# Two-layer graph kernel: value products of two steps in one block of four quads

### What does this kernel compute?

```python
h = relu(layernorm(x))                                   # x: 3327 x 128
x = x + relu((support @ h) @ weight)                     # support: adjacency + identity, scaled by degrees
h = relu(layernorm(x))
q, k, v = ((h @ W.T).reshape(128, 3327, 8) for W in (Wq, Wk, Wv))
a = einsum('dnh,dmh->dnm', q, k) * 128 ** -0.5 + adj + adj   # 128 planes of 3327 x 3327
a = softmax(a, axis=2)
x = x + einsum('dnm,dmh->dnh', a, v).reshape(3327, 1024) @ Wo.T
```

### Which lines change?

One line differs. The cycle still has 24 steps with one sweep unit, two fills and on average two quads each. The first of every two steps now begins with all four quads (`d`), the second has none.

```diff
@@ -48,7 +48,7 @@
     LEAD = 64
-    ORDER = ("bx0y1",) * 24
+    ORDER = ("dx0y1", "x0y1") * 12
     CYCLE = len(ORDER)
     TURN = sum(step.count("x") for step in ORDER)
     HELD = 12
```

### What does the profiler show before the change?

One profiled execution on the slowest core, in us unless ns is written; L12 is line 12 of the kernel. 1 busy time (PEld: TensorE's weight loads), 2 busy tenths in 40 slices (PEclk: granted clock), 3 DMA queues, 4 the chain that ended last, 5 costly groups with the idle time before them and its releaser, 6 DMA issues. The chain is left out here.

```text
span 1936.7 us, 49733 instructions; the slowest of 8 cores (1924.9 to 1936.7 us)
## 1 busy us (share of the span) xinstructions
PE 1772.3 (92%) x19589; PEld 707.8 (37%) x19589; DVE 1747.2 (90%) x2871; ACT 1648.7 (85%) x3196; POOL 1233.9 (64%) x1862
## 2 busy tenths in 40 slices
PE   4348689999999999999999999999999999999997
PEld 3113123333333343334333333333333433334334
DVE  5876989999999999999999989999999999999913
ACT  3114119999999999999999979999999999999995
POOL 6223857667776777667776757677766777677700
PEclk9558558999999999999999989999999999999999
DMA  9995596444344444444365774443444434444231
GB/s 300 329 332 156 120 158 143 118 126 119 103 128 120 118 123 118 118 123 124 102 144 140 126 149 133 115 123 107 124 127 120 111 112 133 115 120 119 79 99 27
DMA packets 247721, 261.49 MB, mean 135 GB/s; under 512 B 97022, under 2 KB 220535, under 8 KB 243775
## 3 DMA queue, kind: packets, MB, share of 16 engines
q1 hardware_dynamic: 228453, 251.16, 47.0%
q10 hardware_dynamic: 19034, 7.16, 2.2%
HBM read 249.92 MB, written 8.33 MB: 133 GB/s over the span
## 5 line engine op out<-in xcount | busy, mean ns | idle before, releaser
L694 DVE CUSTOM_DVE_ANT_0 swept<-X,adj_row 128x1024 f16<-128x1024 f32 x1248 | 1461.9, 1221 | 45.0 <-PE X L727 37.7
L1152 ACT ACTIVATE prob<-S 128x512 f32<-128x512 f32 x2704 | 1403.3, 594 | 26.4 <-PE S L1229 14.6
L1249 PE MATMUL O<-prob,v_pad 128*32 128x256 f32 x10816 | 866.5, 392 | 19.3 <-ACT o_sb L1180 19.3
L1229 PE MATMUL S<-q_blk,k_res 60*128 60x256 f16 x5408 | 866.1, 274 | 17.5 <-ACT S L1166 6.7
L727 PE MATMUL X<-mk,mq 40*128 40x512 f16 x2496 | 769.8, 395 | 18.4 <-DVE m_part L694 15.2
L653 POOL TENSOR_TENSOR sums<-sums 128x512 f32<-128x512 f32 (+4 forms) x520 | 315.7, 607 | 353.6 <-DVE sums L691 318.8
L727 PEld LDWEIGHTS X<-mk,mq 40*128 40x128 f16 x2496 | 229.1, 94 | 550.7 <-DVE m_part L694 355.4
L655 POOL TENSOR_SCALAR sums<-sums 128x512 f32<-128x512 f32 (+4 forms) x520 | 364.3, 701 | 45.5
L1229 PEld LDWEIGHTS S<-q_blk,k_res 60*128 60x128 f16 x5408 | 308.2, 95 | 140.9 <-ACT prob L1152 97.5
L1249 PEld LDWEIGHTS O<-prob,v_pad 128*32 128x32 f32 x10816 | 213.6, 108 | 310.8 <-issue 283.5
L658 POOL TENSOR_TENSOR sums<-sums 128x512 f32<-128x512 f32 (+3 forms) x416 | 288.9, 695 | 34.8
(11 more groups left out here) (108 smaller groups left out, 473.6 us busy)
## 6 DMA issues: line engine op xcount, KB each, us to landing
adj_key<-in_adj_keys SPq DMA_DIRECT2D x338, 256.0 KB, 4.0
adj_row<-in_adj SPq DMA_DIRECT2D x156, 512.0 KB, 4.1
row<-in_adj_own SPq DMA_DIRECT2D x26, 1664.0 KB, 11.8
adj_end<-in_adj SPq DMA_DIRECT2D x52, 128.0 KB, 2.2
mq<-q_planes SPq DMA_DIRECT2D x49, 64.0 KB
out_planes<-o_sb SPq DMA_DIRECT2D x192, 9.0 KB
q_blk<-q_planes SPq DMA_DIRECT2D x78, 32.0 KB
k_res<-k_planes SPq DMA_DIRECT2D x15, 128.0 KB
```

Of the source, the lines that this page charges most:

```text
L694: nc.vector.tensor_tensor_reduce(out=swept[u % 2][:], in0=X[u % 2][:], in1=adj_row[gi % 3][:].rearrange("p (a b) -> p a b", a=2), scale=1. ...
L1152: nc.scalar.activation(prob[born(j, d // 4) % QR][:, d % 4, :], S[b][:], ACT.Exp, scale=2.0).then_inc(s_e[b], 1)
L1229: done = nc.tensor.matmul(S[b][:, t * QB:(t + 1) * QB], k_res[base:base + KR, d // 2, (2 * s + t) * P:(2 * s + t + 1) * P], q_blk[n % 2][b ...
L1249: done = nc.tensor.matmul(O[32 * d:32 * d + 32, 0:QB], v_pad[:, 2 * s + t, 4 * q + d, :], prob[born(j, q) % QR][:, d, t * QB:(t + 1) * QB] ...
```

### How fast was the old version?

| | |
|---|---|
| median of 3 runs | 1934.93 us (1934.56 to 1935.92) |
| profiled execution, its own time | 1938.51 us |
| its span on the slowest core | 1936.7 us |
| TensorE busy (PE) | 1772.3 us, 92% |
| VectorE busy (DVE) | 1747.2 us, 90% |
| ScalarE busy (ACT) | 1648.7 us, 85% |
| GpSimd busy (POOL) | 1233.9 us, 64% |
| mean granted TensorE clock, that core | 0.938 |

### What happened to the run time?

The kernel now needs 4.2% more time.

The kernel with the long blocks took 2017.20 us (median of 4 runs, 2015.57 to 2018.79) against 1934.74 us before: ratio 1.0425, 95% interval 1.0407 to 1.0443, 82 us slower. The profiled execution took 2017.63 us, with a span of 2015.8 us on its slowest core.

The account below looks back on a forecast made before the run. ScalarE was taken to set the pace, with a three-bank loop lengthening rounds without a bias move: 5.14 us a job against 4.76, 0.38 us over 338 jobs making 128 us. Forecast 2058 us, range 1985 to 2115.

Parts of the forecast that it names:

- The two kinds of round: ScalarE's two-step rounds in the long stage: without a bias move 2.46 us instead of 2.08, with one unchanged at 2.61.
- the idle time added on top: ScalarE's 1.5% idle time, kept the same after the change: 4.69 us becomes 4.76 a job before, 5.07 becomes 5.14 after.
- The saving: On TensorE, one entry into the value block saved per two steps, 0.05 to 0.1 us, while TensorE already waits for ScalarE.
- fit inside the round: VectorE in the long stage needs about 2.4 us per two steps and was said to fit inside.
- bank loop: Three banks: fourth fill waits for the first fill's exponential, the long block for that fill; 2.46 us per two steps.

### Why was the prediction right, and where its sum was off?

**The cause.** TensorE fills three score banks in turn, and ScalarE takes an exponential of each fill. The change puts the value products of two steps into one long block of four quads (sixteen instructions), with no fill in it. The prediction said that such a block closes a loop over the three banks that ScalarE can't shorten: the last fill ahead of the block waits for ScalarE to free its bank, the block can start only after that fill, and the next fill, with the next exponential, only after the block. That is what slowed the kernel by 82 us. ScalarE's idle time ahead of its exponentials for score fills rose from 14.6 to 120.6 us, with the same instructions on all engines. Two kernels with half of the long blocks, the same instructions and only another place in the job show that it is no cost of the block itself. With the long block where ScalarE still has its bias move to do (the copy of the adjacency into a bank, once in eight exponentials), the kernel took 1928.6 us; with it two steps later, 2059.1 us. The kernel before took 1934.4 us beside them.

**The loop, term by term.** The parts were given as 0.44 us from first fill to exponential, 0.63 through the exponential to the fourth fill, 0.32 to the block and 1.07 for the block, together 2.46 us. At the end of the changed kernel, with no sweep and no moves on ScalarE, exponentials in groups of four stand 2.40 us apart: 0.43, 0.65, 0.32 and 1.00. Only the block was clearly mis-sized: a following quad costs 0.215 us, not 0.25, as (1.00 - 0.57) / 2 shows. The 0.25 was taken from a covered time less the mean of one product, and the ends of products are modelled. With exponentials of half the columns the same loop took 2.19 us.

**The two kinds of round.** The round without a bias move was to become 2.46 us and the one with it to stay at 2.61. They measure 2.41 and 2.61 us in the timeline, 5.02 us a job for the 5.07 forecast. ScalarE's stall of 0.35 us comes only where no move covers the block.

**The step that was off: the idle time added on top.** The prediction took 1.5% of other idle time on ScalarE before, 0.07 us a job (eight exponentials), and put as much on top of the loops after: 4.76 and 5.14 us a job, 0.38 us more, 128 us in 338 jobs. (With 1935 us before that gives 2063 us; the 2058 us forecast is 5 us less, with no reason given.) The time before was nearly right. From 1200 to 1700 us ScalarE made 836 exponentials before and 798 after, eight to a job: 4.785 and 5.01 us a job. The time after was too high by 0.12 us: 0.05 is the loop (5.07 for 5.02), and 0.07 is the idle time, which isn't there beside the loops. From 700 to 1700 us, where both kernels also change once from one group of heads to the next, the counts are 1658 and 1583, 4.825 and 5.054 us a job; these 0.229 us in 338 jobs make 77 us of the 82.

So other idle time isn't additive: the longer rounds absorb it. ScalarE's copy of the finished output block shows it. Once in 13 jobs it made a job 5.30 us long instead of 4.73 before; after the change the job with the copy takes 5.02 us like every other.

**The saving.** An entry into the value block was to be saved, 0.05 to 0.1 us in two steps, a size that was worked out from no row, and without worth where TensorE waits anyway. Four quads take 1.00 us against twice 0.57, so 0.14 us are saved in two steps. With half of the long blocks, each beside the bias move, the kernel gained 0.36% (0.09% to 0.62%). That such a saving has some worth when nothing stalls is the likely reason, but it isn't shown.

**VectorE.** It takes the row maxima of a later block in the same stage (the sweep), and was said to fit inside the round. In the changed kernel it has 473 us of work in 500. ScalarE's stall is 0.35 us while the sweep runs and 0.33 us at the end of the kernel, where the sweep is over and VectorE has 10.2 us of work in 50: VectorE is no part of the cause. With exponentials of half the columns VectorE becomes the bound, busy 98% of the time while the sweep runs, the order of before and the changed order take 1889.5 and 1911.2 us, and the difference falls from 82 to 22 us. About 7 of the 22 us arise behind the sweep, where the loop of 2.19 us stands bare. The other 14 or so, up to the sweep's end, aren't explained by the bank loop and stay open.

The Trainium skill, "Perfetto Trace Analysis", section "Optimization Strategy", says that one gap that repeats on the engine that should be saturated can mean too little SBUF or PSUM for the next tile. The 0.33 us ahead of every fourth exponential at the kernel's end is such a gap, and the loop above closes over three PSUM banks. A fourth bank was not tried, so that one would remove the gap is not shown.

### What carries over to other kernels?

When a producer in program order feeds a saturated engine over a few buffers, compare the longest stretch without a feed, hand-overs included, with the work that the engine has in hand when the stretch begins. Averages say nothing of it: TensorE saved time here and the kernel lost 82 us. If the consumer has a piece of other work (here a bias move of 0.53 us), put the long stretch beside it: with half of the long blocks, moving them by two steps made 130 us of difference. And idle time that the kernel has already is not to be added to a new wait, which may absorb it.

### What did the runs show that was not expected?

A job can run in one loop from end to end. With half of the long blocks, two steps behind the place that the bias move covers, the period is 5.16 us, more than the 5.02 us of the changed kernel with twice as many, because the bias move falls between the exponential after the stall and the one that the next fills wait for.

The 4.69 us of ScalarE's work in a job, eight exponentials and a move as read while the sweep runs, are not all work. Near the end of the kernel before, where the sweep is over, the same eight and their move take 4.58 us (from the move at 1840.48 us to the next at 1845.06).

TensorE's and its weight loads' busy times move with the spacing, not with the work. From 1200 to 1700 us the changed kernel shows 497.1 us busy with 5638 products against 492.9 with 5918 before. Over the whole span the same 19589 weight loads cover 707.8 us before and 807.3 us after.
